# Group 2's scores from fp16 halves of normalized x instead of an fp32 transposed load, and new queue orders around the end of the first group

**Profile.** The page is one execution under the profiler, slowest core; times in us unless marked ns, Lnnn a source line. Parts: engine busy times, 40 slices in busy tenths (PEclk is TensorE's granted clock), DMA queues, the critical chain, the costliest instruction groups (busy, mean ns, idle before and its releaser), DMA issues.

```text
span 241.0 us, 4118 instructions
## 1 busy us (share of the span) xinstructions
PE 231.7 (96%) x1342; PEld 123.5 (51%) x1342; DVE 183.1 (76%) x363; ACT 158.0 (66%) x275; POOL 85.0 (35%) x188
## 2 busy tenths in 40 slices
PE   8999899999899999998999999999999999999992
PEld 2998536447454454454445544554455444444472
DVE  1675899996899988889968997899739672946543
ACT  2231787993267876995699469946991699066633
POOL 1002076620346485507431743074306130614000
PEclk9999999999999999999999999999999999999998
DMA  6999979999857895899569267836683344335632
GB/s 175 388 424 389 386 250 174 133 305 293 231 116 225 170 306 146 169 116 360 143 131 173 113 152 131 164 120 154 130 164 119 112 82 95 131 87 69 175 152 87
DMA packets 69936, 44.82 MB, mean 186 GB/s; under 512 B 63671, under 2 KB 63927, under 8 KB 67486
## 3 DMA queue, kind: packets, MB, share of 16 engines
q1 hardware_dynamic: 68965, 43.37, 67.6%
q0 software_dynamic: 288, 1.05, 2.6%
q10 hardware_dynamic: 664, 0.18, 0.3%
HBM read 20.42 MB, written 8.39 MB: 120 GB/s over the span
## 4 chain that ended last, share of the span: by engine, by line
PE 51%; DVE 14%; DMA 11%; SPq 9%; POOL 5%; ACT 5%; issue 3%; POOLq 0%; DVEq 0%; ACTq 0%
PE re L607 5%; PE re L605 5%; PE re L606 5%; DMA angle_w<-in_phi 5%; PE im L605 5%; PE im L607 5%; PE im L606 5%; SPq L278 4%; PE score_bank L668 3%; PE im L683 3%; PE im L685 3%; PE im L681 3%; DMA hT<-h_split 3%; PE re L683 2%; PE re L685 2%
## 5 line engine op out<-in xcount | busy, mean ns | idle before, releaser
L457 POOL TENSOR_TENSOR veps<-mv,eps 128x1 f32<-128x1 f32 x28 | 18.1, 646 | 68.3 <-DVE mv L1210 68.3
L914 ACT ACTIVATE h<-x,shift,rstd 128x512 f32<-128x512 f32 x20 | 16.2, 810 | 35.2 <-POOL shift L464 35.2
L668 PE MATMUL score_bank<-a_split,angle_w 128*128 128x77 f16 x240 | 37.8, 199 | 1.1 <-DMA angle_w<-angle_n 1.1
L605 PE MATMUL re<-w_hi,hT 128*128 128x512 f16 x96 | 36.4, 379 | 0.0
L607 PE MATMUL re<-w_hi,hT 128*128 128x512 f16 x96 | 36.4, 379 | 0.0
L606 PE MATMUL re<-w_lo,hT 128*128 128x512 f16 x96 | 36.4, 379 | 0.0
L1228 DVE SCALAR_TENSOR_TENSOR h_split<-h,h_split 128x512 f16<-128x512 f32 x32 | 21.9, 684 | 15.1 <-ACT h_split L918 14.3
L605 PE MATMUL im<-w_hi,hT 128*128 128x512 f16 x84 | 31.8, 379 | 0.8 <-DMA hT<-h_split 0.8
L607 PE MATMUL im<-w_hi,hT 128*128 128x512 f16 x84 | 31.8, 379 | 0.0
L606 PE MATMUL im<-w_lo,hT 128*128 128x512 f16 x84 | 31.8, 379 | 0.0
L668 PEld LDWEIGHTS score_bank<-a_split,angle_w 128*128 128x128 f16 x240 | 22.3, 98 | 10.3 <-DMA angle_w<-angle_n 1.4
(11 more groups left out here) (222 smaller groups left out, 534.4 us busy)
## 6 DMA issues: line engine op xcount, KB each, us to landing
out_rows<-wv SPq DMA_DIRECT2D x7, 1024.0 KB, 3.9
xTb<-in_xT SPq DMA_DIRECT2D x3, 1024.0 KB, 9.7
xb<-in_x SPq DMA_DIRECT2D x3, 1024.0 KB, 5.1
wk<-in_Wk SPq DMA_DIRECT2D x2, 512.0 KB, 5.9
wqT<-in_WqT SPq DMA_DIRECT2D x4, 256.0 KB, 7.5
wv<-in_Wv SPq DMA_DIRECT2D x1, 1024.0 KB, 13.5
wo<-in_Wo SPq DMA_DIRECT2D x1, 1024.0 KB, 16.6
xb<-in_x SPq DMA_DIRECT2D x4, 256.0 KB, 16.8
```

Source lines behind the costliest of these rows:

```text
L457: nc.gpsimd.tensor_tensor(veps2[:, j:j + 1], mv2[:, j, 1:2], eps[:, 0:1], ALU.add).then_inc(eps2_added, 1)
L605: nc.tensor.matmul(bank_[:, :], hT[j][:, 0, k, :], w_hi[part][:, k, :], start=(k == 0), stop=False)
L668: last = nc.tensor.matmul(score_bank[:, KEYS * tile:KEYS * tile + KEYS], xnT[:, tile, term // 2, k, :], a_split[term % 2][:, k, KEYS * bat ...
L914: nc.scalar.activation(h[j % 2][:, :], x2_of[m][:, j, :], ACT.Identity, bias=shift2[:, j:j + 1], scale=rstd2[:, j:j + 1]).then_inc(h_made, 1)
```

**Old kernel.**

| | before |
|---|---|
| median of 3 runs | 241.97 us |
| the profiled execution: its time / its span | 242.83 us / 241.0 us |
| TensorE busy (share of the span) | 231.7 us (96%) |
| VectorE / ScalarE / GpSimd busy | 183.1 us (76%) / 158.0 us (66%) / 85.0 us (35%) |
| granted TensorE clock, mean | 0.996 |
| stretch 50 to 60 us: TensorE, VectorE, ScalarE busy; DMA share | 10.00, 7.49, 5.99 us; 1.04 |
| stretch 60 to 70 us | 9.23, 9.10, 3.87 us; 0.66 |
| stretch 70 to 80 us | 10.00, 9.59, 8.06 us; 0.78 |
| stretch 80 to 90 us | 10.00, 8.89, 7.32 us; 1.00 |
| stretch 90 to 100 us | 9.99, 9.10, 7.89 us; 0.68 |
| stretch 100 to 110 us | 8.90, 7.93, 9.23 us; 0.98 |
| stretch 140 to 180 us | 40.00, 31.60, 32.55 us; 0.66 |

**Task.**

```python
def reference(x, ctx_1024, mask, Wq, bq, Wk, bk, Wv, bv, Wo, bo, theta, theta_noise, phi, phi_noise):
    # x (2, 2048, 512), ctx_1024 (2, 77, 512), all weights 512 x 512, all float32
    def xattn(query, key_value):
        Q = query @ Wq + bq
        K = key_value @ Wk + bk
        V = key_value @ Wv + bv
        scores = einsum('bqh,bkh->bqk', Q, K) / sqrt(512)
        scores = where(mask[:, None, :], scores, -1e9)
        return einsum('bqk,bkh->bqh', softmax(scores), V) @ Wo + bo
    def ffn(x):
        real = x @ cos(theta + theta_noise)
        imag = x @ sin(phi + phi_noise)
        return sqrt(real * real + imag * imag)
    x = x + xattn(layernorm(x), ctx_1024)
    return x + ffn(layernorm(x))
```

**Modification.** Group 2 takes its scores from fp16 halves as the later groups do: its third load of a transposed x (1 MB) and `imag_and_score` are gone, and VectorE, ScalarE, GpSimd and SyncE get the splitting and the transposition of x of group 2. `dense_scores` sets its 48 score products into the last product of group 0 (20 of them) and the first of group 1 (28). The queues of all five engines are put into a new order between about the end of group 0 and the first step of group 1. On SyncE, h tile 3 of group 0 goes ahead of the load of x of group 3, and in every step h tile 3 of a group is transposed after x tiles 2 and 3 of the next group but one; x of group 5 is loaded later. Left out below: waits whose counts shift by one because the split x now begins with group 2, and the removed `imag_and_score` and `score`.

```diff
@@ -318,7 +318,7 @@
...
-                    sp.wait_ge(xn_lo_made, TILES * (m - 3) + j + 1)
+                    sp.wait_ge(xn_lo_made, TILES * (m - 2) + j + 1)
...
@@ -330,20 +330,18 @@
                     transpose_probs(n + 1)
                 if n == 1:
                     sp.wait_ge(scores_mm, 3)
-                    transpose_x(3, [0])
+                    transpose_x(3, [0, 1, 2, 3])
                 else:
                     transpose_h(n, [2])
-                if n > 1:
-                    transpose_h(n, [3])
+                    if n + 2 < GROUPS:
+                        transpose_x(n + 2, [2, 3])
+                transpose_h(n, [3])
                 if n == 1:
-                    transpose_x(3, [1, 2, 3])
-                elif n + 2 < GROUPS:
-                    transpose_x(n + 2, [2, 3])
-                if n == 1:
-                    transpose_h(n, [3])
-                if n in (1, 2):
-                    sp.wait_ge(x2_made, TILES * n)
-                    load_x(n + 5)
+                    sp.wait_ge(sine_made, 4)
+                if n in (2, 3):
+                    sp.wait_ge(x2_made, TILES * (n - 1))
+                if n in (1, 2, 3):
+                    load_x(n + 4)
                 sp.wait_ge(result_made, n)
                 sp.dma_start(out[(n - 1) % 2, (n - 1) // 2], result[:, :, :]).then_inc(stored, 16)
                 if n < LAST:
...
@@ -359,26 +357,24 @@
             transpose_h(0, [0])
             transpose_h(0, [1])
             transpose_h(0, [2])
-            sp.wait_ge(scores_mm, 2)
-            load_xT(0, 1)
+            sp.wait_ge(a_mm, CH)
+            load_x(2)
             sp.wait_ge(vw_hi_ready, 1)
             sp.dma_start(vw_stack[1][REST - KEYS:REST, :, :],
                          vw_stack[0][0:KEYS, :, :]).then_inc(vw_stacked, 16)
-            sp.wait_ge(a_mm, CH)
-            load_x(2)
             sp.wait_ge(vw_lo_ready, 1)
             sp.dma_start(vw_stack[0][KEYS:P, :, :], vw_lo[0:P - KEYS, :, :]).then_inc(vw_stacked, 16)
             sp.dma_start(vw_stack[1][0:REST - KEYS, :, :], vw_lo[P - KEYS:KEYS, :, :]).then_inc(vw_stacked, 16)
             transpose_probs(1)
+            transpose_h(0, [3])
             sp.wait_ge(vw_mm, 2)
             load_x(3)
-            transpose_h(0, [3])
+            transpose_x(2, [0, 1])
+            transpose_h(1, [0])
+            transpose_x(2, [2, 3])
+            transpose_h(1, [1])
             sp.wait_ge(angle_ready, 4)
             load_x(4)
-            transpose_h(1, [0])
-            transpose_h(1, [1])
-            sp.wait_ge(sine_made, 4)
-            load_x(5)
             sp.wait_ge(att_mm, TILES * 2)
             transpose_h(1, [2])
             for n in range(1, GROUPS):
...
@@ -495,14 +492,15 @@
             pool.wait_ge(a_root_made, 1)
             nc.gpsimd.tensor_scalar(a_unscale[:, :], a_root[:, :], 1.0 / A_SCALE, None, ALU.mult).then_inc(a_unscale_made, 1)
             rstd_first(3)
+            pool.wait_ge(a_unscale_made, 1)
+            bound_of_x(2)
             rstd_of_x2(1, 0)
             rstd_of_x2(1, 1)
-            rstd_of_x(2)
+            factor_of_x(2)
             rstd_of_x2(1, 2)
             bound_of_x(3)
             factor_of_x(3)
             rstd_of_x2(1, 3)
-            pool.wait_ge(a_unscale_made, 1)
             rstd_of_x2(2, 0)
             bound_of_x(4)
...
@@ -664,7 +635,7 @@
                 if i == 0:
                     pe.wait_ge(scores_read, m)
                 if r == 0:
-                    pe.wait_ge(xnT_ready[tile], 16 * (m - 2))
+                    pe.wait_ge(xnT_ready[tile], 16 * (m - 1))
                 last = nc.tensor.matmul(score_bank[:, KEYS * tile:KEYS * tile + KEYS], xnT[:, tile, term // 2, k, :],
                                         a_split[term % 2][:, k, KEYS * batch:KEYS * batch + KEYS],
                                         start=(r == 0), stop=(r == 3 * CH - 1))
...
@@ -687,6 +658,27 @@
                     score_product(m, batch, first + 4 * k + 2)
                     score_product(m, batch, first + 4 * k + 3)
                 last.then_inc((re_mm, im_mm)[part], 1)
+
+            def dense_scores(bank_, j, part, chunks, first, counts):
+
+
+                i = first
+                for k in chunks:
+                    nc.tensor.matmul(bank_[:, :], hT[j][:, 0, k, :], w_hi[part][:, k, :], start=(k == 0), stop=False)
+                    for _ in range(counts[0]):
+                        score_product(2, 0, i)
+                        i += 1
+                    nc.tensor.matmul(bank_[:, :], hT[j][:, 0, k, :], w_lo[part][:, k, :], start=False, stop=False)
+                    for _ in range(counts[1]):
+                        score_product(2, 0, i)
+                        i += 1
+                    last = nc.tensor.matmul(bank_[:, :], hT[j][:, 1, k, :], w_hi[part][:, k, :],
+                                            start=False, stop=(k == CH - 1))
+                    for _ in range(counts[2]):
+                        score_product(2, 0, i)
+                        i += 1
+                if k == CH - 1:
+                    last.then_inc((re_mm, im_mm)[part], 1)
 
             def feed_half(part, half, squared):
...
@@ -708,7 +700,8 @@
 
             def first_step():
 
-                feed(1, 0, 0)
+                pe.wait_ge(hT_ready[0], 16 * 2)
+                dense_scores(re_bank[0], 0, 0, range(CH), 20, (3, 2, 2))
                 feed(1, 0, 1)
                 feed(1, 1, 0)
                 feed(1, 1, 1)
...
@@ -793,22 +786,23 @@
             feed_first(2, 0, 0)
             feed_first(0, 1, 1)
             feed_first(2, 0, 1)
-            imag_and_score(1, 0, 0)
-            imag_and_score(1, 1, 4)
+            feed_first(1, 1, 0)
+            feed_first(1, 1, 1)
+            feed_first(2, 1, 0)
             pe.wait_ge(vw_stacked, 3 * 16)
             attend(1, 1, 0)
-            imag_and_score(2, 0, 8)
             attend(1, 1, 1)
             feed_first(3, 0, 0)
+            feed_first(3, 0, 1)
+            feed_first(2, 1, 1)
             attend(1, 1, 2)
-            feed_first(3, 0, 1)
-            imag_and_score(2, 1, 12)
-            feed_first(3, 1, 0)
-            attend(1, 1, 3)
-            feed_first(3, 1, 1)
-            pe.wait_ge(im_squared, 2)
+            pe.wait_ge(re_squared, 4)
             pe.wait_ge(a_hi_made, 1)
             pe.wait_ge(a_lo_made, 1)
+            dense_scores(prep[3], 3, 1, range(0, 2), 0, (2, 2, 1))
+            attend(1, 1, 3)
+            dense_scores(prep[3], 3, 1, range(2, 4), 10, (2, 2, 1))
+            pe.wait_ge(im_squared, 2)
             first_step()
             with pe.Fori(0, 2) as i:
...
@@ -1005,25 +1000,31 @@
             square_first(0, 1)
             act.wait_ge(a_scale_made, 1)
             nc.scalar.activation(a_split[0][:, :, :], a_keys[:, :, :], ACT.Copy, scale=a_scale[:, 0:1]).then_inc(a_hi_made, 1)
+            act.wait_ge(w_ready, 2)
+            square_first(1, 1)
+            high_x(2, 0)
+            high_x(2, 1)
             high_half(1, 0)
             square_first(3, 0)
+            high_x(2, 2)
+            high_x(2, 3)
             high_half(1, 1)
-            square_first(1, 1)
+            square_first(2, 1)
             high_half(1, 2)
-            square_first(2, 1)
 
             def step(n):
 
                 q, r = n + 2, n + 3
-                square(n - 1, 3, 1)
+                if n > 1:
+                    square(n - 1, 3, 1)
                 if n == 1:
                     high_x(3, 0)
                     high_x(3, 1)
-                if n > 1:
-                    high_half(n, 3)
                 if q < GROUPS:
                     high_x(q, 2)
                     high_x(q, 3)
+                if n > 1:
+                    high_half(n, 3)
                 square(n, 0, 0)
                 square(n, 0, 1)
                 if n == 1:
...
@@ -1048,9 +1049,9 @@
                 square(n, 3, 0)
                 high_half(n + 1, 2)
 
+            square(0, 3, 1)
             exps(2)
             high_probs(2)
-            act.wait_ge(w_ready, 2)
             for n in range(1, LAST):
                 step(n)
             square(LAST - 1, 3, 1)
...
@@ -1324,39 +1325,43 @@
             dve.wait_ge(total_scale_made, 1)
             softmax_total(1)
             normal_first(3)
-            low_half(0, 3)
             stats_of_x(2, [0])
             stats_of_x(2, [1])
+            low_half(0, 3)
+            stats_of_x(2, [2])
+            stats_of_x(2, [3])
+            dve.wait_ge(stats1_made, 3)
+            mean_of_x(2)
             dve.wait_ge(a_hi_made, 1)
             nc.vector.scalar_tensor_tensor(out=a_split[1][:, :, :], in0=a_keys[:, :, :], scalar=a_scale[:, 0:1],
                                            in1=a_split[0][:, :, :], op0=ALU.mult,
                                            op1=ALU.subtract).then_inc(a_lo_made, 1)
-            stats_of_x(2, [2])
-            stats_of_x(2, [3])
             residual(1, 0)
```

(63 more changed lines are left out.)

**Outcome.** New time over old: 1.0072, so slower.

| | before | after |
|---|---|---|
| median (6 runs each, same chip) | 242.52 us | 244.38 us (244.04 to 244.96) |
| ratio, with its 95% interval | | 1.0072 [1.0047, 1.0097] |
| the profiled execution: time / span | 242.83 / 241.0 us | 244.33 / 242.5 us |
| TensorE, VectorE, ScalarE, GpSimd busy | 231.7, 183.1, 158.0, 85.0 us | 231.3, 185.8, 161.0, 89.8 us |

The change makes the kernel 1.9 us slower. Ratios leave out the few executions that ran slow at a lower granted clock, two of the last kernel's ten (244.7 us, clock 0.993) among them.

A forecast was written before the change was run, and what follows sets the result against it. The prediction took TensorE to bound the kernel: 241.97 - 1.2 (work) - 1.1 (wait ended) + 1.6 (new waits) = 241.3 us, with 240.9 us likeliest as some waits may be saved; 8 times in 10 between 239.0 and 243.6 us.

The forecast's parts named there:

- The work saved, 1.2 us: TensorE, group 2's scores: 48 fp16 scores (1.68 us) replace 16 fp32 ones (2.86 us), 1.2 us less.
- The wait for x of group 4 ends, 1.1 us: TensorE's wait for transposed x of group 4: x tiles 2 and 3 ahead of h tile 3 should end 1.1 us.
- h tile 3 of group 0 keeps its wait of 0.8 us: TensorE at this tile: issued ahead of a 1 MB load but reached about 2.3 us earlier; 0.8 us left in.
- New waits of 1.6 us: TensorE at group 1's first product, reached near 68 us: h tile behind two x tiles, 1.6 us of new waits.
- The 0.4 us that it took off again: From 241.3 to 240.9 us: the fast GpSimd chain and shorter DMA queue may save some of the waits.
- The way to slower that it named: VectorE, 60 to 80 us: four more splits (2.7 us) delay group 2's softmax; TensorE waits 4 to 5 us, 243.9 us.

The follow-up runs named there:

- the last kernel: Changed kernel with early group 2 scores, low splits of 8 columns, two group 3 statistics moved back, early x load of group 5: 241.90 us, ratio 1.0007.

**Why the prediction was wrong.**

The prediction was 240.9 us, a gain; measured was a loss of 1.9 us, outside the range. The main cause: the fp16 path of group 2's scores, with the queue orders that come with it, makes TensorE wait 4.4 us more and saves it 1.2 us of work. The scores of group 2 end near 73.4 us instead of 67.9 us, and the probabilities and tiles of x that VectorE makes behind them come too late for a TensorE that has less work to do meanwhile. This part alone made the kernel 2.2 us slower (ratio 1.0092 [1.0060, 1.0124]); the other part, h tile 3 behind the x tiles, made it 1.35 us faster by itself (0.9944 [0.9906, 0.9982]).

- **The work saved, 1.2 us: right.** The first product of group 1 with 28 fp16 scores took 3.81 us in the trace after, with a short wait in it, against 2.59 us without scores; the pieces without a wait give 0.035 to 0.036 us a score, and the prediction took 0.035 us.
- **The wait for x of group 4 ends, 1.1 us: right as a mechanism, but it is no term to add to a loss ahead of it.** From group 3's first to its second attention product TensorE took 3.59 us instead of 4.87 us, and the order alone gained 1.35 us. With group 2's part alone, without the new order, these 4.87 us were already down to 3.92 us, since TensorE came later. Whatever makes TensorE late pays for this wait too, so in the changed kernel the order was worth 0.3 us in this stretch; the whole kernels, 1.0092 without it and 1.0072 with it, differ by less than their intervals.
- **h tile 3 of group 0 keeps its wait of 0.8 us: right** (0.8 us after). Its transposition, now ahead of the 1 MB load, landed 3.1 us after its issue instead of 6.6 us, and TensorE came to it about 2.1 us earlier too (counted from the same place of the program).
- **New waits of 1.6 us, at the scores of group 2 and the first product of group 1: the step that failed.** They are 4.4 us. From about 4 us ahead of group 1's attention products to group 2's first one TensorE took 1.47 us more than before with 1.2 us less work, that is 2.65 us of additional waits, and from there to group 3's first attention product 1.70 us more. About 2.1 us stand where the prediction looked; the other 2.2 us (0.5 us for the probabilities of group 2, 1.2 us for x of group 3, 0.5 us for h of group 2) stand behind it, where its sum had nothing. With the 1.2 us of work and the 1.3 us up to group 3's second attention product taken off, 1.9 us of loss are left, as measured. The prediction looked only at the arrival of tiles at the first product of group 1. It did not follow the scores on through the softmax, the mean of x of group 3 and its splits, which stand behind the logits in VectorE's one queue. The 0.4 us that it took off again, for a fast chain through GpSimd and a shorter DMA queue, did not come either: the h tile that the first product of group 1 waits for took 4.7 us to land instead of 3.1 us.
- **The way to slower that it named did happen in kind:** VectorE's added splits, waits of 4 to 5 us in all and 243.9 us; measured were 4.5 us of waits and 244.38 us. That its size came out is in part luck, as the path was only in part the one named: four extra operations of that size in a kernel with the old scores cost 1.2 us (0.9993 against 0.9944), and cutting the added splits down to 8 columns gave 0.6 us (0.9998 against 1.0022) of the 2.7 us that the named path put on them.
- **What the loss is made of, as far as runs show it:** with the scores of group 2 9 us earlier and reading a tile that was there, the kernel was 1.2 us faster than the change (1.0022). VectorE's splits are 0.6 to 1.2 us by the ratios, differences that are themselves uncertain by about 1 us. With the load of x of group 5 early, putting the mean of x of group 3 ahead of the logits was worth 1.16 us (244.35 against 243.19 us); with the load late, as in the change, it was worth nothing (1.0070). These do not add up: with scores early, splits short and statistics and load in their old places, the ratio was 1.0007 where 0.991 to 0.994 was expected. How the loss divides stays open; the added transpositions (DMA engines 97% busy from 60 to 70 us instead of 66%), ScalarE's added splits and the new places of the products on TensorE were not taken away by themselves.

The reason behind the waits for group 2's probabilities and for x of group 3 is read from two lengths; no run tests it by itself. VectorE's piece from the third residual of group 1 to the splits of x of group 3 grew from 10.7 to 13.2 us, and the work that TensorE had to cover it, from group 1's third to group 2's second attention product, shrank from 20.7 to 19.1 us, since 12 dense matmuls (2.6 us) were moved ahead of it and only 1.0 us of score work came in. Before, the cover held without a wait, but with only about 0.5 us to spare: 7.70 us passed from the start of those splits to the second attention product, and TensorE waits for x where it is 7.2 us. The same lengths show why taking costs away did not bring the gain. With the scores early, and so ahead of it, the cover was only 17.4 us. With the splits short as well, VectorE's piece (11.4 us) began 0.64 us after the third attention product, and with the 7.1 us behind it the chain took 19.1 us, so that TensorE had to wait however early both engines were. That is the part of the new order on TensorE which no run put back, and the rival that is left beside the added transpositions.

**What to carry to other kernels.**

Work taken off the busiest engine, or moved ahead in its queue, shortens the time that hides the other engines' chain: before booking the saving, measure the chain's length against the work that covers it, up to the second consumer, not only at the first. A wait later in the program is slack for whoever comes late, so a wait removed and a delay added ahead of it must not both be counted in full. In one in-order queue, an operation that waits for a late result delays everything behind it, whatever that is for.

**What the hardware showed.**

Some of GpSimd's operations on 128 x 1 elements take 0.19 us or several times that, as VectorE's work falls. In the changed kernel with the mean of x of group 3 put ahead of the logits, VectorE and GpSimd (start us, us):

```profile
60.68 0.75 DVE L1236 SCALAR_TENSOR_TENSOR angle_n<-wqT,bound,angle_n 128x512 f16<-128x512 f32 x1
61.35 0.74 DVE L1198 SCALAR_TENSOR_TENSOR x<-att,inv_total,xb 128x512 f32<-128x512 f32 x1
```

```profile
60.77 0.71 POOL L455 TENSOR_TENSOR minus_mean<-zero,mv 128x1 f32<-128x1 f32 x1
61.43 0.56 POOL L458 TENSOR_TENSOR rstd<-veps,minus_half 128x1 f32<-128x1 f32 x1
62.13 0.67 POOL L461 TENSOR_TENSOR shift<-minus_mean,rstd 128x1 f32<-128x1 f32 x1
```

The second, `rstd`, takes 0.55 or 0.56 us also where the other two take 0.19 us. The first took 0.19 us in the change, where VectorE's split began later. Here it ended at 61.48 us, just behind VectorE's split (61.43). The added splits thus delay h of group 1 a second time: from VectorE's mean to the end of the shift it took 2.26 us here, 1.63 us in the change and 1.25 us with the splits cut to 8 columns. A square on ScalarE stands behind that h in its queue, and TensorE waited 1.3 us for it in this kernel, a wait that the change's own trace does not have. It is no cost of the earlier mean: two other kernels with the order of the change up to there have it too (1.1 and 1.3 us), and their way to group 2's first attention product is as long as in the change (27.65 and 27.67 us against 27.73 us). The largest case, in the trace of the change:

```profile
87.95 2.10 POOL L427 TENSOR_TENSOR energy<-veps,mean_squared 128x4 f32<-128x4 f32 x1
```

```profile
87.70 2.29 DVE L1258 TENSOR_TENSOR wv<-x,wk 128x2048 f32<-128x2048 f32 x1 [0.32 <-ACT wk L950]
```

GpSimd's operation ends at 90.05 us, VectorE's at 89.99 us. The Trainium skill, page "SBUF — State Buffer", section "SBUF: two separate sides", says that a VectorE operation with two SBUF inputs and a GpSimd operation that reads SBUF exclude each other for the length of the instruction. The traces agree: with the splits cut to 8 columns, the last of the three operations, the shift, took 0.19 us.

An fp16 score costs TensorE about 0.035 us, though its weight load is a row of 98 ns. The Trainium skill, page "TensorE: Matmul & The Clock Gate", section "Architectural detail: the array is 16× 32×32, not 1× 128×128", says that weight loads can be pulled ahead of matmuls in flight; the spacing in these traces agrees with it.
